# An iterated ODE scan on eight cores: time-split refinement levels, a held-back half of the coupling load, and the end of p built in PSUM

## The diff under test

The time parts of the levels with 4 and 2 steps are now halves of time instead of halves of the channels, so one part's scan hands its last value to the next. The cells of 16 take no slopes; p on cells of 16 and 8 is one flat scan of the nodes after them (`slow_scan`), used in the next round, and none is run on cells of 4. Level 2 has p scans by half. Slopes are made on GpSimd. Round 0's scan of p, `bend`, tanh and growth are placed ahead of the drive. The second half of `coup` is issued after the first gather has landed. In the sweep, p's end is summed in PSUM by matmuls and clipped with two Relu on ScalarE; `begin` of `y` moves to stage 0; `change` and the cell changes are added in one PSUM bank each (`spread`), with shares of runs of 4. Stay-warm matmuls move from behind the stages (16) to the first round (12) and in front of the sweep (6).

```diff
-WARM_UP, WARM_PATH = 11, 16
+WARM_UP, WARM_DRIVE, WARM_SWEEP = 11, 12, 6
...
-            sp.dma_start(coup[:], coupling).then_inc(coup_loaded, 16)
+            sp.dma_start(coup[:, sets[0][1]], coupling[:, sets[0][1]]).then_inc(coup_loaded[0], 16)
+            sp.wait_ge(pair_loaded[0], 16)
+            sp.dma_start(coup[:, sets[1][1]], coupling[:, sets[1][1]]).then_inc(coup_loaded[1], 16)
...
-                            a.activation(p_end[:, h], p[:, :, steps(h)], ACT.Copy, scale=P_KEPT).then_inc(p_part_ready[h], 1)
...
+                for h in range(NB):
+                    act.wait_ge(p_turned[h], 1)
+                    a.activation(p_over[:, h], sums[h][1][:], ACT.Relu, scale=P_PSUM, bias=over_bias[:, 0:1]).then_inc(p_beyond_ready[h], 1)
+                    a.activation(p_under[:, h], sums[h][1][:], ACT.Relu, scale=-P_PSUM, bias=under_bias[:, 0:1]).then_inc(p_beyond_ready[h], 1)
+                for h in range(NB):
+                    act.wait_ge(p_off_ready[h], 1)
+                    a.activation(p_miss[:, :, after(h)], sums[h][1][:], ACT.Copy, scale=P_PSUM).then_inc(p_miss_ready, 1)
...
+            see(0, 0)
+            stay_warm(WARM_DRIVE)
...
+            see(5, 0)
+            pe.wait_ge(square_z_ready, BEFORE[4] + 1)
+            lay_pair(5, 1)
+            pe.wait_ge(bend_z_ready, BEFORE[4] + 1)
+            lay_rest(5, 1)
+            pe.wait_ge(gain_z_ready, BEFORE[4] + 1)
+            lay_sums(5, 0)
+            see(5, 1)
+            pe.wait_ge(gain_z_ready, BEFORE[4] + 2)
+            for b in range(NB):
+                if b:
+                    lay_sums(5, b)
+                pe.wait_ge(tanh_z_ready, BEFORE[5] + b + 1)
+                couple_z(5, b, every)
+                slow(5, b)
+                close(5, b).then_inc(sums_z_ready, 1)
+
+            stay_warm(WARM_SWEEP)
...
+                        for of, scale in P_PARTS[k]:
+                            pe.wait_ge(own_ready[h], P_READY[of] + 1)
+                            t.matmul(own_p, own_eye[scale][:], own_of[of][:, h].rearrange("p c t -> p (c t)"), start=(of, scale) == P_TERMS[0], stop=False, skip_group_check=True)
                         if k == STAGES - 1:
...
+                            t.matmul(sums[h][1][:], kept_eye[:], p[:, :, steps(h)], start=False, stop=False, skip_group_check=True).then_inc(p_turned[h], 1)
+                for h in range(NB):
+                    own_p = sums[h][1][:].rearrange("p c t -> p (c t)")
+                    pe.wait_ge(p_beyond_ready[h], 2)
+                    t.matmul(sums[h][1][:], next_eye[:], p[:, :, after(h)], start=False, stop=False, skip_group_check=True)
+                    t.matmul(own_p, over_eye[:], p_over[:, h].rearrange("p c t -> p (c t)"), start=False, stop=False, skip_group_check=True)
+                    t.matmul(own_p, under_eye[:], p_under[:, h].rearrange("p c t -> p (c t)"), start=False, stop=True, skip_group_check=True).then_inc(p_off_ready[h], 1)
+                for h in range(NB):
+                    pe.wait_ge(p_miss_ready, h + 1)
+                    for j in range(CELL):
+                        m = t.matmul(p_sums[:, :, h * CELLS // NB:(h + 1) * CELLS // NB], eye_brief[:], middle(p_miss, h * TB + 1 + j, CELLS // NB),
+                                     start=h == j == 0, stop=False, skip_group_check=True)
                 m.then_inc(p_summed, 1)
 
+                pe.wait_ge(change_ready, 1)
+                for b, cs in sets:
+                    t.matmul(spread[b], eye_brief[:], change[:, cs, 1:], start=True, stop=False, skip_group_check=True)
...
+                    if i == 0:
+                        pe.wait_ge(p_pair_ready, 1)
+                        m = t.matmul(cell_sums, eye_brief[:], p_pair[:], start=False, stop=False, skip_group_check=True)
...
+                pe.wait_ge(cell_change_ready, ROUNDS)
...
+                    t.matmul(to, eye_brief[:], by_run(cell_change[1], b).to_broadcast([P, *to.shape[1:]]), start=False, stop=False, skip_group_check=True)
+                pe.wait_ge(steps_ready, 1)
...
+                    for r in range(RUN):
+                        t.matmul(to[:, :, :, r::RUN], share_eye[r + 1][:], some, start=False, stop=False, skip_group_check=True)
+                    for g in range(1, CELL // RUN):
+                        m = t.matmul(to[:, :, :, g * RUN:(g + 1) * RUN], share_eye[g * RUN][:], some, start=False, stop=g == CELL // RUN - 1, skip_group_check=True)
...
+            pool.wait_ge(level_ready, 1)
+            for m, of in ((4, drive_of[4]), (2, drive_of[2]), (1, drive)):
+                g.tensor_tensor(slope_of[m][:], of[:, :, 0::2], of[:, :, 1::2], ALU.subtract).then_inc(slopes_ready, 1)
...
+            def slow_scan(m, wait, node=None):
+
+                dve.wait_ge(*wait)
+                v.tensor_tensor_scan(flat(of_level[m]["p"]), flat(of_level[m]["keep"]), flat(node or of_level[m]["node"]), 0.0, ALU.mult, ALU.add).then_inc(p_z_ready, 1)
...
+            slow_scan(16, (lapped, 1))
+            bend(0, 0)
...
+            for r in range(LAST - 1):
+                if r:
+                    bend(r, 0)
+                gain_at(r, 0)
+                node_scan(r, 0)
+                if r < LAST - 2:
+                    slow_scan(SCHEDULE[r], (node_ready, BEFORE[r] + 1))
...
+            for b in range(NB):
+                slow_z(b)
+                bend(LAST, b)
+            gain_at(LAST, 0)
+            node_scan(LAST, 0)
+            settle(0)
+            middle_points(0)
+            gain_at(LAST, 1)
+            v.tensor_copy(of_level[2]["gain"][:, 1, :, 0], q[:, :, TB]).then_inc(lapped, 1)
+            dve.wait_ge(lapped, 3)
+            node_scan(LAST, 1)
+            settle(1)
+            middle_points(1)
...
-            def end_p(h):
-
-                dve.wait_ge(p_part_ready[h], 1)
-                dve.wait_ge(p_turned[h], 1)
-                axpy(p_end[:, h], sums[h][1][:], P_PSUM, p_end[:, h]).then_inc(p_end_ready[h], 1)
-                dve.wait_ge(p_end_ready[h], 1)
-                v.tensor_scalar(p_end[:, h], p_end[:, h], -CLAMP - SHIFT, CLAMP - SHIFT, ALU.max, ALU.min).then_inc(p_end_ready[h], 1)
-                dve.wait_ge(p_end_ready[h], 2)
-                v.tensor_tensor(p_miss[:, :, after(h)], p_end[:, h], p[:, :, after(h)], ALU.subtract).then_inc(p_miss_ready, 1)
...
+                    if k == 0:
+                        dve.wait_ge(y_free, 1)
+                        dve.sem_inc(y_free, -1)
+                        for c in range(NC):
+                            m = v.scalar_tensor_tensor(y[:, c], drive[:, c], bias_t[:, c:c + 1], q[:, c, 1:], ALU.subtract, ALU.add)
+                        m.then_inc(y_begun, 1)
...
-                for b, cs in sets:
-                    v.tensor_tensor(y[:, cs], y[:, cs], change[:, cs, 1:], ALU.add).then_inc(y_begun, 1)
```

More of the change, by code:

```diff
@@ L33, in parts @@
 def parts(m):
-    return [(b, slice(b * NC // PARTS_OF[m], (b + 1) * NC // PARTS_OF[m])) for b in range(PARTS_OF[m])]
+    n = cells(m) // PARTS_OF[m]
+    return [(b, slice(b * n, (b + 1) * n)) for b in range(PARTS_OF[m])]
 def cells(m):
@@ L137, in program @@
         eye_brief = sb("eye_brief", [P, P], BF16)
-        share_eye = [sb(f"share_eye{i}", [P, P], BF16) for i in range(4)]
+        share_eye = {of: sb(f"share_eye{of}", [P, P], BF16) for of in SHARES}
         ones = sb("ones", [P, P])
@@ L212, in both_of @@
[L212 to L216, removed]
-        def rest_of(r, b):
[L219 to L226, removed]
+            n = cells(m) // PARTS_OF[m]
@@ new lines, in program, with pair_of, sums_of, both_of @@
+        sums_banks = [[flat_sums[r % 2][1]] for r in range(LAST - 1)] + [[flat_sums[0][1], flat_sums[1][1]]] * 2
+        def pair_of(r, b):
+            return bank_of(pair_banks[r][b], SCHEDULE[r])
+        def sums_of(r, b):
+            return bank_of(sums_banks[r][b], SCHEDULE[r])
+        def both_of(b):
+            n = cells(2) // NB
+            return rest_banks[LAST][b][:, :2 * NC * n].rearrange("p (two c k) -> p two c k", two=2, k=n)
+        def rest_of(r, b):
+            return both_of(b)[:, 0] if r == LAST else bank_of(rest_banks[r][b], SCHEDULE[r])
@@ L227, in program, with felt_of, run_of, inner @@
+        def felt_of(b):
+            return both_of(b)[:, 1]
+        def run_of(m, name, b):
+            return of_level[m][name][:] if m >= 8 else of_level[m][name][:, b]
+        def inner(m, name, b):
+            return run_of(m, name, b)[:, :, 3 if m >= 8 else 1:]
+        start_loaded, bias_loaded, eye_loaded = (sem(n) for n in ("start_loaded", "bias_loaded", "eye_loaded"))
+        coup_loaded = [sem(f"coup_loaded{b}") for b in range(SETS)]
         x_loaded = [sem(f"x_loaded{b}") for b in range(SETS)]
@@ L359, in _ @@
+                for b, ks in parts(m):
                     act.wait_ge(square_z_ready, BEFORE[r] + b + 1)
[L360 to L369, removed]
```

(113 more changed lines are left out.)

464 lines of the change are left out of this document (241 added, 223 removed).

## What the kernel has to compute

```python
ix = (grid + 1.0) * 0.5 * (L - 1)              # L = 512, grid = cond_2048
x = x + (w0 * x[:, i0] + w1 * x[:, i0 + 1])
def _derivative(q, p, drive, coupling, bias):
    i_couple = tanh(q) @ coupling.T            # 512 x 512
    dq = q - q ** 3 / 3.0 - p + drive + i_couple + bias
    dp = EPSILON * (q + ALPHA - BETA * p)
    return (dq, dp)
# 256 times: an RK4 step (DT = 0.01), q and p clipped to +-20; q = p = cond_2048 at the start
x = x + q_trace
```

## The kernel as it stood

| what | value |
|---|---|
| median of 3 runs | 101.49 us (101.12 to 101.64) |
| the profiled execution | 101.76 us; span of its slowest core, 6: 99.6 us (cores 97.7 to 99.6) |
| PE / DVE / ACT / POOL busy | 62.9 / 65.0 / 41.0 / 11.4 us |
| VectorE idle before the scans of p in the first path (L720) | 8.9 us, 5 times, on PE |
| granted PE clock, 10 to 25 us / 48 to 60 us / 60 to 84 us / 84 to 97 us | 0.50 / 0.76 / 1.00 / 0.52 |
| DVE busy, 60 to 77 us | 15.17 of 17 us |
| chain: last three `y` operations of L860, from 88.03 us | 1.27 us |
| chain: two `y` operations of L873, from 90.50 us | 1.28 us |

### Profiler output for the unedited kernel

How to read it: one execution, slowest core, us unless ns; L and a number is a source line. 1 busy time by engine, 2 the same in 40 slices (tenths; PEclk the granted TensorE clock), 3 DMA queues, 4 the chain that set the end, 5 groups by cost and what they waited for, 6 DMA issues and landing times.

```text
span 99.6 us, 1678 instructions; the slowest of 8 cores (97.7 to 99.6 us)
## 1 busy us (share of the span) xinstructions
PE 62.9 (63%) x583; PEld 49.2 (49%) x583; DVE 65.0 (65%) x174; ACT 41.0 (41%) x107; POOL 11.4 (11%) x46
## 2 busy tenths in 40 slices
PE   5941000486889899800699998667699998022750
PEld 5930000266758787500699875434266787012320
DVE  0553179955255551779930668999679999999260
ACT  3940173032423706843950397589734000352000
POOL 7678960000000000000000000000000000000000
PEclk9998555555699999999556999999999999555555
DMA  1799820000000000000000000000000000000022
GB/s 27 28 348 314 258 105 0 0 3 7 3 0 0 0 7 0 0 0 0 0 0 7 0 0 0 0 0 0 0 0 10 0 0 0 0 0 0 0 105 105
DMA packets 1479, 3.31 MB, mean 33 GB/s; under 512 B 448, under 2 KB 576, under 8 KB 1344
## 3 DMA queue, kind: packets, MB, share of 16 engines
q1 hardware_dynamic: 864, 2.16, 7.9%
q0 software_dynamic: 320, 1.05, 3.6%
q10 hardware_dynamic: 288, 0.00, 0.1%
HBM read 2.69 MB, written 0.52 MB: 32 GB/s over the span
## 4 chain that ended last, share of the span: by engine, by line
DVE 26%; PE 15%; issue 7%; ACT 2%; DVEq 0%; ACTq 0%
PE sums L554 10%; DVE cubic L781 3%; DVE tanh_step L777 3%; DVE point L652 3%; DVE change L834 2%; PE sums L607 2%; ACT tanh_q L402 2%; PE sums L557 2%; DVE y L860 1%; DVE p_end L652 1%; DVE q_end L652 1%; DVE mean L652 1%; DVE y L873 1%; PE sums L602 1%; DVE p_end L795 1%
## 5 line engine op out<-in xcount | busy, mean ns | idle before, releaser
L554 PE MATMUL sums<-tanh_q,coup 128*128 128x128 f32 x64 | 10.2, 335 | 6.0 <-ACT tanh_q L402 6.0
L554 PEld LDWEIGHTS sums<-tanh_q,coup 128*128 128x128 f32 x64 | 10.0, 249 | 6.7 <-ACT tanh_q L402 6.2
L527 PE MATMUL sums<-tanh_z,coup_half 128*128 128x16 f16 (+3 forms) x96 | 4.2, 188 | 8.9 <-DVE coup_half L697 8.5
L443 PE MATMUL unread<-ones 128*128 128x128 f32 x54 | 8.8, 337 | 1.1 <-POOL ones L623 1.1
L443 PEld LDWEIGHTS unread<-ones 128*128 128x128 f32 x54 | 8.5, 248 | 1.3 <-POOL ones L623 1.1
L527 PEld LDWEIGHTS sums<-tanh_z,coup_half 128*128 128x128 f16 x96 | 3.9, 103 | 9.8 <-DVE coup_half L697 8.7
L355 ACT ACTIVATE tanh_z<-sums 128x128 f16<-128x128 f32 (+2 forms) x8 | 2.3, 288 | 14.9 <-PE sums L451 14.8
L402 ACT ACTIVATE tanh_q<-point 128x512 f32<-128x512 f32 x6 | 3.8, 630 | 9.7 <-DVE point L805 5.7
L570 PEld LDWEIGHTS sums<-tanh_step,coup_half 128*128 128x128 f16 x96 | 5.5, 98 | 3.3 <-DVE tanh_step L777 2.8
L720 DVE TENSOR_TENSOR_SCAN p_z<-keep_z,p_from_z,mixed 128x32 f16<-128x32 f32 (+2 forms) x16 | 3.3, 270 | 5.9 <-PE mixed L451 5.9
L570 PE MATMUL sums<-tanh_step,coup_half 128*128 128x128 f16 x96 | 6.4, 219 | 1.0 <-DVE tanh_step L777 1.0
(11 more groups left out here) (159 smaller groups left out, 155.1 us busy)
## 6 DMA issues: line engine op xcount, KB each, us to landing
coup<-coupling SPq DMA_DIRECT2D x1, 1024.0 KB
x_t<-x SPq DMA_DIRECT2D x2, 256.0 KB
out<-y SPq DMA_DIRECT2D x2, 256.0 KB, 2.0
eye<-identity SPq DMA_DIRECT2D x1, 64.0 KB, 2.4
pair_x<-x_pairs,row POOLq DMA_INDIRECT x4, 7.6
start<-cond_of ACTq DMA_DIRECT2D x1, 2.0 KB, 2.1
bias_t<-bias ACTq DMA_DIRECT2D x1, 2.0 KB
```

The source lines that it names most:

```text
L443: t.matmul(unread[:], ones[:], ones[:], start=True, stop=True)
L527: t.matmul(sums_of(m, b)[:, c - cs.start], coup_half[:, j, P * c:P * (c + 1)], own["tanh"][:, j], start=r == 0 and c == j == 0, stop=False ...
L554: t.matmul(into[:, c], coup[:, j, P * c:P * (c + 1)], tanh_q[0][:, h, j], start=c == j == 0, stop=False)
```

## Expected

Bounds: the TensorE/VectorE first path, VectorE-bound sweep stages, and the tail. Savings 3.3 + 0.5 + 3.1 + 5.7 = 12.6 us give 88.9 us; 0.6 us for added work gives 89.5 us, range 86.5 to 93.5.

## Timing with the edit

Run time went down by 16.1%.

The kernel after takes 85.5 us (median of 4 runs, 84.64 to 86.76) against 101.56 us of the kernel before in the same comparison (4 runs, 101.12 to 102.04): a ratio of 0.839, 95% interval 0.831 to 0.847. Forecast were 89.5 us and a range from 86.5 us.

What follows compares the result with a forecast made beforehand.

Steps and rivals of the forecast that it cites:

- the first path: Rounds of guesses before the sweep, alternating TensorE and VectorE: 1.0 us from round 0, 2.3 us from rounds 1 to 4.
- the start of the sweep: Last round's first gain to the second point, 16.4 us: full-clock coupling matmuls leave VectorE's list, about 13.3 us, saving 3.1 us.
- p's end: In the tail, the two ends of p leave VectorE, saving 3.57 us.
- the rest of the tail: Behind p's end: first coupling round loses 0.9 us but gains 1.3 us from y's work; second saves 0.5, spread 1.3.
- The gathers: Before the first path, VectorE awaits them 3.56 us; holding back half of the coupling lands them sooner, saving 0.5 us.
- rounds 1 to 4: In the first path: flat p scans one round late and fewer slope matmuls save 2.3 us.
- the last round: End of the first path, up to its first gain: the prediction assigned it no saving, 0 us.
- The 0.9 us that the prediction set against it: In the tail, ScalarE's Relus and the longer matmul chain hold the first coupling round back by about 0.9 us.
- the first coupling round: In the tail, change scan to first cell_felt: Relus and matmuls cost 0.9 us, y's departed work gives 1.3 us; forecast 0.4 us.
- The second: Second coupling round of the tail, from the first to the second cell_felt: 0.5 us saved.
- The spread: End of the tail, up to the last y: begun before the step is known, it saves 1.3 us.
- The strongest way to slower: The first path's cheaper guess misses the loop's bound, so a second sweep runs, about 140 us; chance of slower 0.04.

## Review

### Why the prediction was too cautious

**What the kernel gained.** It took 85.5 us instead of 101.56 us, 16.1 us less, where 12.0 us were forecast. The main cause is the first path, the six rounds of guesses in which TensorE and VectorE take turns: from the last fold of the drive to the last round's first gain it went from 24.59 to 17.64 us, 6.95 us less on the slowest cores, where 3.3 us were forecast. Next come the start of the sweep (3.67 us), p's end off VectorE (3.58 us) and the rest of the tail (2.14 us). The gathers took 1.74 us back on the profiled core. These sum to the 14.60 us between the spans. By the medians of the eight cores the first path gave 7.0 us and the start of the sweep 3.2 us, and the gathers took 0.1 us.

**The step that failed: the first path.** The prediction took 2.3 us for rounds 1 to 4 and nothing for the last round. Rounds 1 to 4 gave 3.80 us. With four chunk scans of p a round, the two largest slope folds and 35 slope matmuls put back together, 3.0 us return; with the scans alone 0.42 us, with seventeen of the matmuls alone 0.8 us. So the main cause is the length of both engines' lists: the folds in front of round 1's bend (1.0 us, with that round's scans), the slope matmuls ahead of round 2 at 1.2 GHz (0.7 us alone) and those ahead of round 4 (up to 0.8 us, with its scans). The time of the p scans, which the prediction named first, was mostly hidden in waits for TensorE. The 3.0 us hold 0.6 us by which round 1 then took longer than in the kernel before. In rounds 2 to 4, 1.46 us of 3.42 us did not return; of these, narrower node matmuls in round 2 (1.09 us before, 0.67 us after, for four) make 0.42 us by the traces, and the rest is open.

**The term that was left out: the last round, 2.12 us.** In the kernel before, VectorE's list had the odd points of p, 0.69 us behind a wait of 1.16 us for ScalarE, in front of the last gains, though nothing in the gains needs them. The change moves them behind. Put back in front, they cost 1.87 us in this round on every core; the other 0.25 us were not tested. The prediction read the gain's start but not what stood before it in the same list.

**The start of the sweep, forecast 3.1 us, measured 3.67 us (3.2 us by the medians of the cores).** The mechanism held: full clock on TensorE, and then VectorE's list as the limit. Half of q is settled early, six matmuls bridge the gap (0.67 us of idle time are left), and the 32 first fp32 matmuls take 3.84 us instead of 6.49 us. VectorE then runs from the lifts through `y` to the points with no idle time put down to another engine; the stretch took 12.75 us, where its list was estimated at 13.3 us. Without the bridging matmuls, TensorE was idle for 2.0 us, the clock fell on four of eight cores and their second point came 1.2 us later; on the others nothing changed. The bridge is worth at most that.

**p's end, forecast 3.57 us, measured 3.58 us.** With three operations a half back on VectorE the stretch from the first `q_end` to the `change` scan was 7.27 us again. The 0.9 us that the prediction set against it, for Relus and longer matmul chains, did not appear: VectorE had no wait for the sums of p, and the first coupling round took 1.20 us less, not 0.4 us. The second took 0.71 us less, where 0.5 us were forecast. In the sum of the tail 5.77 us of terms were written as 5.7 us, which changes nothing.

**The spread, forecast 1.3 us, measured 0.31 us.** Its seven narrow matmuls a set take 1.17 us (0.85 and 0.32), the four of before 1.08 us; the granted clock was 0.51 at 78 to 81.4 us, and 0.52 at 84 to 97 us before. The columns written fell, the time didn't, and only the earlier begin was won. The clock has a share: on core 5 of the kernel after, which was granted 0.82 in the first 1.4 us of its spread, the stretch took 3.25 us instead of 4.03 us.

**The gathers, forecast +0.5 us, measured -1.74 us** on the slowest core, +0.9 us on core 6. Here the trace shows something that was not expected; see the last section. As the time of the kernel is that of its slowest core, a late gather on one of eight sets it.

**The strongest way to slower**, a second sweep of the loop, did not happen: the profile has one execution of every stage.

### What to carry to other kernels

Walk the in-order list in front of each milestone, not only the operation that the change names: a 0.7 us operation with a wait that nobody needs yet cost 1.9 us. A list on one engine can be hidden behind the other's: 3.1 us of scans put back on VectorE cost 0.42 us. When a forecast is a sum of such terms, look for stretches to which it assigns nothing; 2.12 of the 3.65 us that were missing in the first path sat there. After 2.0 us without work for TensorE, four of eight cores here ran on at the low clock and four at the high one, so read all cores before a saving by clock is claimed.

### What the runs showed of the hardware

**VectorE and GpSimd hold each other up.** The scan that makes round 0's nodes takes 0.32 us in round 1 for the same shape, but 1.07 to 1.10 us in round 0, on all eight cores of the kernel after. GpSimd then runs the slope operation, and both end at about the same time (POOL timeline, core 4; the first row is the second gather):

```profile
5.63 3.03 POOL L789 DMA_INDIRECT pair_x<-x_pairs,row  x1 [0.30 <-issue]
...
21.21 1.03 POOL L799 TENSOR_TENSOR slope_of<-drive 128x512 f16<-128x512 f32 x1
```

The Trainium skill, in SBUF — State Buffer, section "Who interferes with whom", has an exclusive lock between a VectorE instruction with two SBUF inputs and a GpSimd instruction that reads SBUF; by that rule, the trace agrees: the scan began 0.14 us behind GpSimd's operation, ran 0.75 us longer and ended 0.18 us past it. So the slopes on GpSimd cost about 0.75 us there. No kernel was run without them, but one core of the kernel with both halves of the coupling sent at once (core 5) shows what is at stake: its scan of the nodes began while the smaller slope operations ran, took 0.47 us and ended 0.17 us past them; the scan of p behind it met the large one and took 0.97 us instead of 0.33 us, and round 1 took 2.24 us instead of 2.85 us.

**Gathers beside a run of VectorE operations are late on some cores.** A gather's instruction on GpSimd usually takes 0.95 us. In the kernel after the second took 3.0 us on cores 0, 2, 4 and 7: on these VectorE had begun its 16 products of the identity 0.17 to 0.21 us before it, and it ended 1.0 us after them (core 4: 5.42 + 2.25 = 7.67 us; the gather 8.66 us). Where the products began later, or only 0.02 us earlier (core 6), it took 0.95 us. The kernel before shows long ones on cores 2, 3 and 5 (2.17 to 2.75 us), where the gather ended 0.1 us after the products, on two of them though it had begun 0.5 us ahead; on core 7, with the same lead, it took 0.95 us. On the four cores the third gather was used at 14.4 to 16.6 us, on the others at 12.4 to 14.9 us, and they have the four latest folds. With both halves of the coupling sent at once, three cores had the long gather, but used the third at 14.1 to 14.9 us; so the held-back half may be what makes the delay worse. This is read from the traces of all cores, and the cause is not shown; no kernel was run with the products moved away.

**The clock after equal idle time differs.** After 2.01 us of idle TensorE, one core is granted 0.50 and another 1.00 at 40 to 42 us of the same run, and after 2.5 us in another kernel, the clock fell on five cores of eight. After 0.67 us it stayed at 2.4 GHz on all eight cores of the kernel after (3.84 us for the 32 matmuls).
